# Order of turns and products in the last three groups of a DLRM tower

### What does this kernel compute?

```python
e = jnp.stack([tbl_0[ids[:, 0]], ..., tbl_31[ids[:, 31]]], axis=1)   # [512, 32, 256]
iu, ju = jnp.triu_indices(32, k=1)
z = jnp.einsum('bnd,bmd->bnm', e, e)[:, iu, ju]                      # [512, 496]
h = jnp.concatenate([z, dense_ctx], axis=1)                          # [512, 512]
h = jnp.maximum(h @ W_top1 + b_top1, 0.0)                            # 512 -> 512
h = jnp.maximum(h @ W_top2 + b_top2, 0.0)                            # 512 -> 256
y = h @ W_top3                                                       # 256 -> 1
```

### Which lines change?

`LATE` is 12. For the groups 13, 14 and 15 the products of the group before (`multiply(g - 1)`) come first, ahead of all four turns of the group, and the copies of their diagonals come first on ScalarE and VectorE. The third chunk's `pack` and `second_layer` move ahead of the turns too, its `first_layer` behind the first turn of group 13, and its `third_layer` from group 15 to group 14. ScalarE's part of each layer moves with it. Nothing else is altered.

```diff
--- before.py
+++ after.py
@@ -57,6 +57,7 @@
     WARM_UP = 30
     FILLERS = 16
     FIRST_ROWS = HALF + 1
+    LATE = 3 * GPC
     BIAS_DMAS = 3
     assert D == 2 * P and F == QUAD and H1 == 4 * P and ND == HALF
     assert UPG == 4 and QUAD == QPG * TPQ * FPG
@@ -365,18 +366,27 @@
             pe.wait_ge(looked_dve, SMALL)
             for g in range(GROUPS):
                 done = g // GPC - 1
+                late = g > LATE
+                if late:
+                    multiply(g - 1)
+                    if g % GPC == 1:
+                        pack(done)
+                    if g % GPC == 2:
+                        second_layer(done)
                 for i in range(BANKS):
                     turn(g, i)
-                if done >= 0 and g % GPC == 3:
+                    if late and g % GPC == 1 and i == 0:
+                        first_layer(done)
+                if done >= 0 and g % GPC == (2 if done == LATE // GPC - 1 else 3):
                     third_layer(done)
-                if g:
+                if g and not late:
                     multiply(g - 1)
-                if done >= 0 and g % GPC == 1:
-                    pack(done)
-                if done >= 0 and g % GPC == 2:
-                    second_layer(done)
+                    if done >= 0 and g % GPC == 1:
+                        pack(done)
+                    if done >= 0 and g % GPC == 2:
+                        second_layer(done)
                 turn(g, BANKS)
-                if done >= 0 and g % GPC == 1:
+                if done >= 0 and g % GPC == 1 and not late:
                     first_layer(done)
             multiply(GROUPS - 1)
             for _ in range(FILLERS):
@@ -494,18 +504,27 @@
             act.wait_ge(looked_dve, SMALL)
             for g in range(GROUPS):
                 done = g // GPC - 1
+                late = g > LATE
+                if late:
+                    copy_diagonals(g - 1, slice(0, QPG))
+                    if g % GPC == 1:
+                        copy_packed(done)
+                    if g % GPC == 2:
+                        finish_h2(done)
                 copy_small(g)
                 for i in ACT_UNITS:
                     copy_unit(g, i)
-                if done >= 0 and g % GPC == 3:
+                    if late and g % GPC == 1 and i == 0:
+                        finish_h1(done)
+                if done >= 0 and g % GPC == (2 if done == LATE // GPC - 1 else 3):
                     finish_y(done)
-                if g:
+                if g and not late:
                     copy_diagonals(g - 1, slice(0, QPG))
-                if done >= 0 and g % GPC == 1:
-                    copy_packed(done)
-                    finish_h1(done)
-                if done >= 0 and g % GPC == 2:
-                    finish_h2(done)
+                    if done >= 0 and g % GPC == 1:
+                        copy_packed(done)
+                        finish_h1(done)
+                    if done >= 0 and g % GPC == 2:
+                        finish_h2(done)
             for q in range(QPG):
                 copy_diagonals(GROUPS - 1, slice(q, q + 1))
             c = CHUNKS - 1
@@ -579,8 +598,10 @@
             dve.wait_ge(looked_act, SMALL)
             dve.wait_ge(looked_dve, SMALL)
             for g in range(GROUPS):
+                if g > LATE:
+                    copy_diagonals(g - 1, slice(0, QPG))
                 copy_unit(g, DVE_UNITS[0])
-                if g:
+                if g and g <= LATE:
                     copy_diagonals(g - 1, slice(0, QPG))
                 copy_unit(g, DVE_UNITS[1])
                 if g and g % GPC == 0:
```

### Where does the old version spend its time?

One profiled execution on the slowest core, in us unless ns is written; L12 is line 12 of the kernel. 1 busy time (PEld: TensorE's weight loads), 2 busy tenths in 40 slices (PEclk: granted clock), 3 DMA queues, 4 the chain that ended last, 5 costly groups with the idle time before them and its releaser, 6 DMA issues.

```text
span 172.0 us, 2977 instructions
## 1 busy us (share of the span) xinstructions
PE 151.9 (88%) x1138; PEld 138.4 (80%) x1138; DVE 74.3 (43%) x152; ACT 71.0 (41%) x150; POOL 110.0 (64%) x116
## 2 busy tenths in 40 slices
PE   7699999897989888979998897999886889996894
PEld 7587767675879877969987796998776889986793
DVE  1396969592352254521315453131545201504621
ACT  3245453534463364235436423543642215623310
POOL 1777777777777777777777777777777777200000
PEclk9999999999999999999999999999997899999999
DMA  4999999989643334343333434333333434200000
GB/s 92 259 248 280 251 262 263 239 234 202 192 128 99 116 97 119 92 112 105 103 111 99 118 91 115 102 108 106 106 111 91 117 96 114 72 0 4 2 0 0
DMA packets 9658, 21.76 MB, mean 126 GB/s; under 512 B 3208, under 2 KB 3848, under 8 KB 9593
## 3 DMA queue, kind: packets, MB, share of 16 engines
q0 software_dynamic: 5376, 14.69, 30.5%
q1 hardware_dynamic: 3851, 6.82, 15.9%
q10 hardware_dynamic: 418, 0.07, 0.3%
HBM read 21.56 MB, written 0.00 MB: 125 GB/s over the span
## 4 chain that ended last, share of the span: by engine, by line
PE 51%; DMA 15%; POOL 13%; issue 7%; DVE 5%; SPq 4%; ACT 3%; POOLq 0%; DVEq 0%; ACTq 0%
PE gram L316 26%; DMA small_sb<-small_tables 13%; POOL rows L271 13%; PE turned L302 9%; PE gram L285 5%; PE p L334 4%; PE p L342 2%; PE gram L395 2%; DVE sums L555 2%; SPq L243 2%; DVE e L548 2%; DMA rows<-tables,idx 2%; ACT sums L414 1%; SPq L238 1%; PE turned L402 1%
## 5 line engine op out<-in xcount | busy, mean ns | idle before, releaser
L271 POOL DMA_INDIRECT rows<-tables,idx x112 | 109.8, 981 | 37.4 <-issue 33.2
L316 PE MATMUL gram<-e 128*128 128x128 f32 x512 | 61.8, 280 | 1.6 <-issue 1.6
L316 PEld LDWEIGHTS gram<-e 128*128 128x128 f32 x512 | 60.0, 196 | 2.4 <-issue 2.4
L555 DVE COPY sums<-gram 32x256 f32<-32x256 f32 (+1 forms) x34 | 19.5, 575 | 55.8 <-PE gram L316 55.6
L414 ACT ACTIVATE sums<-gram 32x256 f32<-32x256 f32 (+1 forms) x34 | 19.6, 576 | 49.8 <-PE gram L316 49.6
L302 PE MATMUL turned<-ident,rows 128*128 128x128 f32 x224 | 30.0, 275 | 7.9 <-DVE e L548 4.9
L302 PEld LDWEIGHTS turned<-ident,rows 128*128 128x128 f32 x224 | 24.8, 141 | 11.0 <-DVE e L548 7.8
L548 DVE COPY e<-turned 128x512 f32<-128x512 f32 (+1 forms) x32 | 17.2, 555 | 21.5 <-PE turned L302 21.1
L285 PE MATMUL gram<-one_hot,small_hi 125*128 125x512 f32 x64 | 20.5, 402 | 2.7 <-DVE small_lo L534 2.7
L414 ACT ACTIVATE e<-turned 128x512 f32<-128x512 f32 x32 | 18.8, 601 | 4.2 <-PE turned L302 2.7
L285 PE MATMUL gram<-one_hot,small_lo 125*128 125x512 f32 x64 | 19.8, 391 | 0.0
(11 more groups left out here) (46 smaller groups left out, 64.0 us busy)
## 6 DMA issues: line engine op xcount, KB each, us to landing
small_sb<-small_tables SPq DMA_DIRECT2D x6, 448.0 KB, 17.2
rows<-tables,idx POOLq DMA_INDIRECT x112, 2.8
ids_all<-ids_small SPq DMA_DIRECT2D x4, 256.0 KB, 10.3
small_sb<-small_tables SPq DMA_DIRECT2D x4, 224.0 KB, 5.7
w_sb<-w SPq DMA_DIRECT2D x1, 512.0 KB
w_sb<-w_pairs SPq DMA_DIRECT2D x9, 48.0 KB
small_sb<-small_tables SPq DMA_DIRECT2D x4, 104.0 KB
w_sb<-w_pairs SPq DMA_DIRECT2D x11, 16.0 KB
```

Source lines behind the costliest of these rows:

```text
L271: pool.indirect_dma_start(rows[:, g % ROW_GROUPS, j, :], None, tables, bass.IndirectOffsetOnAxis(idx[:, g, j:j + 1], 0)).then_inc(row_in[g ...
L316: last = nc.tensor.matmul(gram[:, g % 2, q, t, :], e[:, g % 2, kd, cols], e[:, g % 2, kd, cols], start=(kd == 0), stop=(kd == KD - 1))
L555: last = nc.vector.tensor_copy(diagonal_sums(g, n, quads), diagonal(g, n, quads))
```

### How long did it take before?

| what | value |
|---|---|
| median of 3 runs | 173.87 us (172.61 to 173.93) |
| profiled execution | 173.87 us, span 172.0 us |
| PE busy, PEld busy | 151.9 us (88%), 138.4 us (80%) |
| POOL busy | 110.0 us (64%) |
| DVE busy, ACT busy | 74.3 us (43%), 71.0 us (41%) |
| granted TensorE clock over the span | 0.99 |
| copies of diagonals L555 and L414 | 575 and 576 ns each |
| copy of a unit L548 and L414 | 555 (both widths) and 601 ns |
| copy of the small part L414 | 419 ns |

### Faster or slower?

Change in run time: +1.1%.

| kernel | median, us | runs |
|---|---|---|
| before | 173.03 (171.52 to 176.16) | 20 |
| changed | 174.90 (173.61 to 177.71) | 20 |

The ratio is 1.0111, 95% interval 1.0079 to 1.0143: the change costs about 1.9 us. Ratios and their intervals here leave out the executions that are over 1.5% above the fastest of their kernel, while the medians and ranges count them all. The profiled execution of the changed kernel took 175.31 us with a span of 173.5 us and a granted clock of 1.00.

The account below looks back on a forecast made before the run. TensorE sets the pace, with ScalarE and VectorE copies between its products. A gain of 3.6 us at group 12, partly paid back, leaves the last products 1.1 us earlier: 173.87 - 1.1 = 172.8, rounded up to 172.9 us, range 171.9 to 174.6.

Parts of the forecast that it names:

- the saving of 3.6 us: Products of group 12: predicted to end at 132.75 us instead of 136.4, if the clock holds.
- The clock, 1.6 us: Products of group 12: claimed to take 3.74 us instead of 5.37 at a granted clock of 0.68.
- the forecast 155.3: Start of the last products, those of group 15: predicted at about 155.3 us, 1.1 us earlier than 156.41.
- The start of the products of 12, 2.0 us: Group 12's products, no longer behind group 13's turns, were to start at about 129.0 us instead of 131.01.
- The payment: Groups 13 to 15: turns and copies no longer overlap the previous group's products, paying back part of the 3.6 us gain.
- the last stretch: Between products of 14 and 15: diagonals 1.2, small part 0.3, unit 0 0.6, last turn 0.4, copy 0.45; about 3.0 us.
- the small part: A wait after the diagonals and before unit 0, ahead of the last products: 0.3 us.
- The strongest way to the slower side: A clock fall in the idle 1.8 us before group 12's products or new 1 us gaps: 1.6 us more, 174.5 us.

### Why was the prediction wrong?

The prediction was 172.9 us, a slight gain within 1%, in a range of 171.9 to 174.6. Measured were 174.9 us against 173.0. Below, "the products of 12" are the matmuls of group 12, the "turns" are TensorE's transposes of gathered rows, and the "diagonals" are the parts of a group's products that ScalarE and VectorE copy out of PSUM.

**The main cause of the measured loss.** From the start of the products of 12 to the start of those of 15 the order before takes 23.76 us at full clock, and the new order 27.01: 3.25 us more, as the sum of 0.66 (12 to 13), 0.95 (13 to 14) and 1.64 (14 to 15). With the products first, nothing hides the turns of a group and the copies behind them, and the copies of the diagonals stand ahead of the copies that free the turns' PSUM banks and fill `e`. The place of those diagonals is the larger part: with their copies put behind the group's other copies and nothing else touched, the way was 24.96 us, 2.05 less, and the kernel took 171.9 us, ratio to before 0.995 (0.990 to 0.9997). The other 1.20 us are what the bare turns and the moved layers cost together. Against the loss stands a gain only at the front, in the step from the products of 11 to those of 12: 5.52 us instead of 7.57 to 8.24 where TensorE had waited for rows (three traces), and instead of 5.99 where it had not (one). The loss is therefore 3.25 minus 0.5 to 2.7 us, or 0.5 to 2.8 us, and the measured 1.9 lies in it.

**The step that failed: the saving of 3.6 us.** The prediction took the products of 12 as ending 3.6 us earlier, and paid back 2.5 us of it behind them. The saving was 2.0 us from an earlier start and 1.6 us from a clock that would no longer fall, both read from one trace.

- The clock, 1.6 us. The trace had a fallen clock (0.68) in those products. A second trace of the same kernel ran them at full clock in 3.74 us. Of 25 later runs of the kernel before, 16 had a mean granted clock of at least 0.999, and their median was 172.5 us; of the 20 runs of the changed kernel 11 had it, and their median was 174.6. So the clock did not make the loss, which is about 2.2 us among these runs. It made the baseline too high: without the fall, the kernel before would have started its last products at 154.8 us in that trace, and the forecast 155.3 was already a loss of 0.5 us. The prediction named this possibility (the times before might differ by such a fall) and then left it out of its sum.
- The start of the products of 12, 2.0 us. It was read from an execution in which TensorE had caught up with the gathers and waited for rows. When the groups started 3.5 us later, the same step was 5.99 us instead of 7.57, and the new order could win only 0.47. The prediction took one trace's wait for a property of the kernel. The old order turned group 13 ahead of the products of 12, so at this place a late TensorE found its rows landed and stopped waiting; this took up 1.58 of the 3.5 us. The new order has no such wait and passes a late start on: with 2.15 us of idle products put ahead of the groups, the kernel before lost 0.3 us (interval -0.3 to 0.9), and the changed one 2.3 by the ratios (1.1 us either way) and 1.5 by the medians.

**The payment was too small as well.** From the start of the products of 12 to that of 15 the forecast was 129.0 to 155.3, or 26.3 us, a payment of 2.5 us against 23.76. Measured were 27.01, a payment of 3.25. From the products of 11 to those of 13, 16.96 us were forecast and 16.81 measured; to those of 14, 25.06 and 25.27. The rest is in the last stretch: 3.0 us from the end of the products of 14 to the start of those of 15 was forecast, and 3.45 measured. The order of its terms (diagonals, small part, unit 0, last turn, its copy) was right: the last turn started at 156.80 us, as soon as ScalarE had copied unit 0. One term is low by the prediction's own trace, the small part with 0.3 us, where the copy takes 0.42.

**How the 2.0 us between 172.9 and 174.9 come about.** The forecast time was the measured 173.87 us less the 1.1 us by which the last products would start earlier than at 156.41. Both 173.87 and 156.41 contain the fallen clock, so it drops out: it spoiled the comparison with before, but is not in this miss. In the changed kernel's trace the last products start 2.57 us after the forecast 155.3: 0.67 us because the way from the products of 11 to those of 15 was 32.53 us instead of 31.86, and 1.90 us because the groups started at 46.92 us instead of 45.02. The forecast was tied to that 45.02, the earliest start in all eight traces. What one can say of the other runs is an estimate: as the steps behind the start repeat in both traces of this order, the median of 174.9 speaks for a usual start near 46.5 us.

**The strongest way to the slower side.** In the prediction it was said to be a fall of the clock in the new gaps. The changed kernel's trace holds 1.00 through the products of 12, and the kernel is 1.9 us slower by the medians all the same. The real way was the plain sum against an undisturbed baseline.

**What stays open.** The moved layers were not undone by themselves. With them in place and the diagonals copied last, the step from 12 to 13 is 10.50 us, 0.13 less than in the order before, so they cost nothing to be seen there; how much of the 0.95 us from 13 to 14 is theirs is not known. With group 15 alone put back into the old order the steps give 1.22 us and the medians 2.2 us; the difference of 1.0 us is about the noise of the two ratios together (0.95 us), and no run explains it further.

### What carries over to other kernels?

Compare a reordering with a trace in which nothing accidental happened in the stretch it acts on, or take the accident out of the baseline before counting; a step that differs between two executions of one kernel (7.57 and 5.99 us here) is slack and not a fixed cost. Ask also where the traced execution stands among others: this one had the earliest start of its groups. Work that runs ahead of a product, such as the next group's turns, here both hid its own copies and took up 1.6 us of a late start, and both were lost when the product was put first. If the product has to come first, put the copies that free its successor's banks ahead of the copies that only empty its result: that change of order alone was worth 1.26 us in one group here and 0.79 in another.

### What did the hardware show?

The granted clock fell in the products of group 12 in two traces, to 0.68 and 0.74 over the stretch, between its levels of 2.4 and 1.2 GHz, each time behind a stretch in which TensorE waited for rows three times. The kernel with the new order in group 15 alone had three such waits too (0.38, 0.94 and 0.69 us), was busy 1.99 of the 4.00 us ahead of the products, and kept its clock. Busy time by stretch (the granted clock is the third number from the end), first for that kernel, then for the kernel before with the start delayed:

```profile
128.00:132.00 4.00, 1.99 (x15) 1.31 (x13) 3.88 (x6) 2.21 (x4) 3.09 (x4) 1.00 0.39 110
132.00:135.60 3.60, 3.60 (x35) 3.60 (x34) 0.16 (x1) 0.60 (x1) 2.69 (x4) 1.00 0.33 97
```

```profile
127.00:132.00 5.00, 2.70 (x19) 2.02 (x19) 4.04 (x6) 2.21 (x4) 3.78 (x5) 0.92 0.38 106
132.00:137.00 5.00, 5.00 (x36) 5.00 (x35) 0.00 (x0) 0.60 (x1) 3.78 (x5) 0.74 0.37 105
```

So one execution with such waits loses 1.2 to 1.6 us, and another nothing. The Trainium skill, in "TensorE: Matmul & The Clock Gate", Part 1, calls the number of slow matmuls at the start of a kernel "run-variable". These traces show the like in the middle of a kernel: 5.37, 4.97 and 3.74 us for the same 32 products behind waits for rows.

The start of the groups itself moved by 3.5 us between executions (products of 0 at 45.02 to 48.50 us), while the last gather started at 146.72 to 147.72 us in all of them. The two latest starts, 48.50 and 47.88 us, are in the two traces whose clock had fallen in the lookups between 36 and 41 us, to 0.75 and 0.84. First the kernel before, second trace, then the one with the diagonals behind the units:

```profile
36.00:41.00 5.00, 5.00 (x18) 3.99 (x17) 4.77 (x12) 1.89 (x6) 3.95 (x4) 0.75 0.92 243
```

```profile
36.00:41.00 5.00, 5.00 (x20) 3.99 (x20) 4.19 (x11) 1.68 (x5) 4.06 (x4) 0.84 0.96 232
```

In the other six traces the clock was full there and the starts lie between 45.02 and 46.92 us. A mean clock of 0.99 over an execution therefore doesn't say where the clock fell.
